# A language-model tower: tokens spread by TensorE, attention rows normalised as rows, top two on all tiles at once, rank one-hots in fours

**Profile.** One profiled execution on the slowest core, in us unless ns is written; L12 is line 12 of the kernel. 1 busy time (PEld: TensorE's weight loads), 2 busy tenths in 40 slices (PEclk: granted clock), 3 DMA queues, 4 the chain that ended last, 5 costly groups with the idle time before them and its releaser, 6 DMA issues. The chain is left out here.

```text
span 1245.6 us, 28296 instructions
## 1 busy us (share of the span) xinstructions
PE 995.2 (80%) x6425; PEld 862.9 (69%) x6425; DVE 993.4 (80%) x2849; ACT 653.0 (52%) x1824; POOL 815.3 (65%) x1162
## 2 busy tenths in 40 slices
PE   0048866699997112599999999999999999996887
PEld 0013645689997001578899999999999999996565
DVE  3353888467777676289999999999999999997897
ACT  1035220155554123177777777777777777773443
POOL 0030110367773775189999999999999999996353
PEclk9999955599999555599999999999999999998899
DMA  5251110499996344000000000000000000000233
GB/s 133 90 151 52 38 35 0 150 328 339 328 345 226 98 131 131 7 18 21 21 17 16 22 16 16 19 19 16 16 22 17 16 19 19 16 16 5 68 95 107
DMA packets 86447, 99.67 MB, mean 80 GB/s; under 512 B 9570, under 2 KB 70860, under 8 KB 85868
## 3 DMA queue, kind: packets, MB, share of 16 engines
q1 hardware_dynamic: 81612, 89.44, 22.4%
q0 software_dynamic: 4800, 9.84, 3.2%
HBM read 29.76 MB, written 24.90 MB: 44 GB/s over the span
## 5 line engine op out<-in xcount | busy, mean ns | idle before, releaser
L1487 DVE SCALAR_TENSOR_TENSOR late<-bank,tap_col,late 128x255 f32<-128x255 f32 (+2 forms) x384 | 154.9, 473 | 0.0
L520 POOL DMA_INDIRECT early<-xd,slot_row x82 | 79.1, 965 | 81.3 <-DVE slot_row L1341 62.4
L1477 DVE SCALAR_TENSOR_TENSOR late<-bank,tap_col,late 128x255 f32<-128x255 f32 (+2 forms) x192 | 92.1, 480 | 13.2 <-ACT late L1125 8.6
L601 POOL TENSOR_TENSOR late<-late 128x512 f32<-128x512 f32 x64 | 81.9, 1280 | 6.8 <-DVE late L1532 3.9
L520 POOL DMA_INDIRECT early<-yd,pos_u x68 | 64.4, 948 | 29.6 <-issue 17.4
L781 PE MATMUL bank<-ident,early 128*128 128x128 f32 x34 | 15.6, 460 | 80.9 <-ACT xT L1064 66.1
L756 PE MATMUL bank<-down_w,early 128*128 128x128 f32 x656 | 79.6, 275 | 0.0
L1041 ACT ACTIVATE early<-bank,up_w 128x256 f32<-128x256 f32 x164 | 68.7, 474 | 19.4 <-PE bank L746 19.4
L756 PEld LDWEIGHTS bank<-down_w,early 128*128 128x128 f32 x656 | 76.5, 192 | 0.0
L643 POOL TENSOR_TENSOR late<-arena,trib_bc 128x512 f32<-128x512 f32 x32 | 42.9, 1344 | 49.9 <-DVE late L1574 47.1
L746 PE MATMUL bank<-x_hi,up_w 128*128 128x256 f32 x328 | 70.1, 296 | 2.4 <-DMA up_w<-arena 2.4
(11 more groups left out here) (286 smaller groups left out, 3511.2 us busy)
## 6 DMA issues: line engine op xcount, KB each, us to landing
up_w<-arena SPq DMA_DIRECT2D x41, 514.0 KB
down_w<-arena SPq DMA_DIRECT2D x41, 448.0 KB, 4.6
out<-late SPq DMA_DIRECT2D x32, 256.0 KB, 2.3
rows_r<-sd SPq DMA_DIRECT2D x64, 102.0 KB
yd<-early SPq DMA_DIRECT2D x41, 128.0 KB, 4.3
arena<-in_x SPq DMA_DIRECT2D x8, 544.0 KB
sd<-up_w SPq DMA_DIRECT2D x34, 128.0 KB, 1.8
late<-late SPq DMA_DIRECT2D x64, 64.0 KB, 1.9
```

The lines of the kernel that those rows point to most:

```text
L520: g.indirect_dma_start(out=dst, out_offset=None, in_=src, in_offset=bass.IndirectOffsetOnAxis(ap=rows, axis=0)).then_inc(S[sem], 16)
L601: g.tensor_tensor(gated, y[:, s], zs[:, s], ALU.mult).then_inc(S["k_gt"], 1)
L1477: v.scalar_tensor_tensor(out=acc[:, s, 2, j:T], in0=P_BC[:, 0:T - j], scalar=tap_col[:, 2, TAPS - 1 - j:TAPS - j], in1=acc[:, s, 2, j:T], ...
L1487: v.scalar_tensor_tensor(out=acc[:, s, n, j:T], in0=P_X[:, n * T:(n + 1) * T - j], scalar=tap_col[:, n, TAPS - 1 - j:TAPS - j], in1=acc[:, ...
```

**Starting point.**

| | us |
|---|---|
| median of 3 runs | 1244.65 (1244.36 to 1245.69) |
| the profiled execution | 1247.58 |
| its span | 1245.6 |
| PE busy | 995.2 (80%) |
| DVE busy | 993.4 (80%) |
| POOL busy | 815.3 (65%) |
| ACT busy | 653.0 (52%) |

**Computes.**

```python
h = _L0_tok_ref(x, L0_tok_embed_weight, 512)          # embedding rows, D = 128
h = h + _L0_attn_ref(_layernorm(h), attn_w)           # softmax(tanh(q W k)) over the 256 positions
h = h + _L0_ffn_ref(_layernorm(h), router_w, ...)     # 8 experts, each row goes to its top two
h = h + _L1_attn_ref(_layernorm(h), ...)              # state-space scan, 4 heads, chunks of 64
h = h + _L1_ffn_ref(_layernorm(h), ...)               # two lower-triangular products with a gelu
```

**Change tried.** Five things change, all in the first part.

- `x` is copied once, to 64 partitions (`tok_i`), cast to fp32r (`tok_r`), and PE spreads it: for each sequence a product with one column of the unit matrix `sel_r`, read 68 times, writes its 256 ids to 68 partitions of a bank. DVE compares two sequences at a time out of the bank. The counts of the first 40 sequences are summed by ACT (`accum_out`), the other 24 by one reduce of DVE. The weight transposes stand after step 23 of the 32 on PE.
- The embedding is centred first (`embc`), so that the attention rows come out centred (`crows`). POOL squares them (`csq`) and adds the mean back for `h1rows`; DVE sums the squares of a row, ACT takes the root, DVE inverts four values a partition and multiplies (`xrows`). The rows are stored as they are to `xd`; they are transposed once, for the logits, which PE makes from `hT`. The loop of normalising and routing, with its means by products and its transposing back, is gone. The loops are written out, and four buffers (`row_st0` to `row_st3`) hold the rows that SP stores.
- The top two are found on all 34 tiles at once, by maximum, comparison and a descending count `rev8` that picks the first of equals.
- The rank one-hots are built for two tiles and both choices in one instruction, in fp32r (`row_id` is centred to fit), in x_hi, x_lo and up_w.
- POOL's rounding of w1 and SP's loads for the experts (`ld_ffn`) no longer wait for the tokens.

```diff
+    sp.dma_start(tok_i, x).then_inc(S["tok_ld"], 16)
     att = [(emb_sb[:, :], emb), (attn_sb[:, :], attn_w)]
     for dst, src in att:
         sp.dma_start(dst, src).then_inc(S["ld_att"], 16)
-    for n in range(TOKN):
-        sp.dma_start(tok[:, n], bc_rows(x[n * TOKB:(n + 1) * TOKB, :], V)).then_inc(S[f"tok_ld{n}"], 16)
     sp.dma_start(w1_sb, w1.rearrange("e d f -> d e f")).then_inc(S["ld_w1"], 16)
...
+    for k in range(B // GA + 1):
+        q, p = k % 4, (k - 1) % 4
+        if k < B // GA:
+            sp.wait_ge(S["at_h"], k + 1)
+            sp.dma_start(hd.rearrange("(b v) d -> v b d", v=V)[:, k * GA:(k + 1) * GA, :], h1rows[:, q]).then_inc(S[f"row_st{q}"], 16)
+        if k >= 1:
+            sp.wait_ge(S["at_x"], k)
+            sp.dma_start(xd.rearrange("(b v) d -> v b d", v=V)[:, (k - 1) * GA:k * GA, :], xrows[:, p]).then_inc(S[f"row_st{p}"], 16)
...
     pool.wait_ge(S["ld_w1"], 16)
-    pool.wait_ge(S["tok_used"], B // TOKB)
...
+    pool.wait_ge(S["e_ln"], 1)
+    for k in range(B // GA):
+        q, s, c = k % 4, k % 2, k % 3
+        pool.wait_ge(S["at_c"], k + 1)
+        wait_past(pool, "at_ss", k - 1)
+        g.tensor_tensor(csq[:, s], crows[:, c], crows[:, c], ALU.mult).then_inc(S["at_sq"], 1)
+        wait_past(pool, f"row_st{q}", 32 * (k // 4))
+        g.tensor_tensor(h1rows[:, q].rearrange("v j d -> v (j d)"), crows[:, c].rearrange("v j d -> v (j d)"),
+                        stat[0:V, 6:7].to_broadcast([V, GA * D]), ALU.add).then_inc(S["at_h"], 1)
...
+    pe.wait_ge(S["tok_r"], 1)
+    for n in range(B // 2):
+        wait_past(pe, "tok_used", n - 3)
+        for b in range(2 * n, 2 * n + 2):
+            last = mm(bank[4 + n % 4][0:V, (b % 2) * T:(b % 2 + 1) * T], sel_r[:, b:b + 1].to_broadcast([B, V]), tok_r, start=True, stop=True)
+        last.then_inc(S["tok_b"], 1)
+        if n == 23:
+            pe.wait_ge(S["ld_rout"], 16 * N_ROUT)
+            for c in range(4):
+                last = t.transpose(bank[0][:, c * P:(c + 1) * P], win_rows[:, c, :], ident[:, :])
+            last.then_inc(S["w_tr"], 1)
...
+    pe.wait_ge(S["e_cnta"], 2 * COUNT_DVE)
+    pe.wait_ge(S["tok_used"], B // 2)
     mm(bank[4][0:V, 0:B], expT[:, :], counts[:, :], start=True, stop=True).then_inc(S["e_den"], 1)
...
+    def logits_of(k):
+        pe.wait_ge(S["at_s"], k + 1)
+        for n in range(k * GA * V // P, (k + 1) * GA * V // P):
+            last = mm(bank[0][:, n * E:(n + 1) * E], hT[:, n * P:(n + 1) * P], router_sb[:, :], start=True, stop=True)
+        last.then_inc(S["r_lg"], 1)
+    for k in range(B // GA + 4):
+        if k < B // GA:
             pe.wait_ge(S["at_w"], k + 1)
-            wait_past(pe, "at_h", k - 1)
-            mm(bank[r][0:V, :], expT[:, :], weighted[:, r].rearrange("p j d -> p (j d)"),
+            wait_past(pe, "at_c", k - 1)
+            mm(bank[5 + k % 2][0:V, :], expT[:, :], weighted[:, k % 2].rearrange("p j d -> p (j d)"),
                start=True, stop=True).then_inc(S["at_num"], 1)
...
+        if 0 <= k - 3 < B // GA:
+            pe.wait_ge(S["at_x"], k - 2)
+            wait_past(pe, "at_s", k - 4)
             for j in range(GA):
-                last = t.transpose(bank[3 - r][:, j * V:(j + 1) * V], h1rows[:, 1 - r, j, :], ident[0:V, 0:V])
+                last = t.transpose(bank[(3, 7)[(k - 3) % 2]][:, j * V:(j + 1) * V], xrows[:, (k - 3) % 4, j, :], ident[0:V, 0:V])
             last.then_inc(S["at_t"], 1)
...
+        if k >= 4:
+            if k == 4:
+                pe.wait_ge(S["w_trc"], 3)
+            logits_of(k - 4)
...
-            last = mm(bank[4][:, 0:NSL], lo_hot[:, q % HOT, :], hi_row[:, q % HOT, :],
+            last = mm(bank[4][:, 0:NSL], lo_hot[c % 2][:, j, :], hi_row[:, q % HOT, :],
...
+    for n in COUNT_ACT:
+        act.wait_ge(S["tok_used"], n + 1)
+        for b in range(2 * n, 2 * n + 2):
+            wait_past(act, "e_cnta", b - 3)
+            a.activation(unused[:, b % 4, :], onehot[:, b, :], ACT.Copy, accum_out=counts[:, b:b + 1]).then_inc(S["e_cnta"], 1)
     act.wait_ge(S["e_cnt"], 1)
...
+    act.wait_ge(S["e_cnta"], 2 * COUNT_DVE)
+    for k in range(B // GA + 3):
+        if k < B // GA:
             wait_past(act, "at_num", k - 1)
             for j in range(GA):
-                last = a.activation(weighted[:, r, j, :], lne[:, :], ACT.Copy, scale=counts[:, bass.ds(k * GA + j, 1)])
+                last = a.activation(weighted[:, k % 2, j, :], lne[:, :], ACT.Copy, scale=counts[:, k * GA + j:k * GA + j + 1])
             last.then_inc(S["at_w"], 1)
...
+        if 0 <= k - 1 < B // GA:
+            act.wait_ge(S["at_ss"], k)
+            a.activation(sdv_h[:, (k - 1) % 4, :], ssq[:, (k - 1) % 4, :], ACT.Sqrt, bias=eps_ln[0:V, :], scale=1.0 / D).then_inc(S["at_sd"], 1)
+        if k >= 3:
+            act.wait_ge(S["at_t"], k - 2)
+            a.copy(hT[:, (k - 3) * GA * V:(k - 2) * GA * V], bank[(3, 7)[(k - 3) % 2]][:, 0:GA * V]).then_inc(S["at_s"], 1)
...
+    dve.wait_ge(S["const_ok"], 16)
+    dve.wait_ge(S["tok_ld"], 16)
+    v.tensor_copy(tok_r, tok_i).then_inc(S["tok_r"], 1)
+    for n in range(B // 2):
+        dve.wait_ge(S["tok_b"], n + 1)
+        v.tensor_scalar(onehot[:, 2 * n:2 * n + 2, :].rearrange("v b t -> v (b t)"), bank[4 + n % 4][0:V, :], vocab[:, :], None,
+                        ALU.is_equal).then_inc(S["tok_used"], 1)
+    dve.wait_ge(S["tok_used"], B // 2)
+    v.tensor_reduce(counts[:, 2 * COUNT_DVE:B], onehot[:, 2 * COUNT_DVE:B, :], AX.X, ALU.add).then_inc(S["e_cnt"], 1)
+    dve.wait_ge(S["e_den"], 1)
+    v.reciprocal(rden[:, :], bank[4][0:V, 0:B]).then_inc(S["e_rden"], 1)
...
+    for k in range(B // GA + 2):
+        if k < B // GA:
             dve.wait_ge(S["at_num"], k + 1)
-            wait_past(dve, "at_t", k - 1)
-            wait_past(dve, f"row_st{r}", 16 * m)
+            wait_past(dve, "at_h", k - 2)
+            wait_past(dve, "at_x", k - 2)
             for j in range(GA):
...
+                last = v.scalar_tensor_tensor(out=crows[:, k % 3, j, :], in0=bank[5 + k % 2][0:V, j * D:(j + 1) * D],
+                                              scalar=rden[:, k * GA + j:k * GA + j + 1], in1=embc[:, :], op0=ALU.mult, op1=ALU.add)
+            last.then_inc(S["at_c"], 1)
+        if k >= 2:
+            q = (k - 2) % 4
+            dve.wait_ge(S["at_sd"], k - 1)
+            v.reciprocal(rstd_h[:, q, :], sdv_h[:, q, :]).then_inc(S["at_rs"], 1)
+        if 0 <= k - 1 < B // GA:
+            dve.wait_ge(S["at_sq"], k)
+            v.tensor_reduce(ssq[:, (k - 1) % 4, :], csq[:, (k - 1) % 2], AX.X, ALU.add).then_inc(S["at_ss"], 1)
+        if k >= 2:
+            dve.wait_ge(S["at_rs"], k - 1)
+            wait_past(dve, f"row_st{q}", 32 * ((k - 2) // 4))
+            wait_past(dve, "at_t", k - 5)
+            v.tensor_tensor(xrows[:, q], crows[:, (k - 2) % 3], rstd_h[:, q, :].unsqueeze(2).to_broadcast([V, GA, D]), ALU.mult).then_inc(S["at_x"], 1)
+    def each(ap):
+        return ap.unsqueeze(2).to_broadcast([P, NTILE, E])
+    every = rev8[:, :].unsqueeze(1).to_broadcast([P, NTILE, E])
+    dve.wait_ge(S["r_lg"], B // GA)
     dve.wait_ge(S["w1_cut"], 2)
+    link(v.tensor_copy(logits[:, :, :].rearrange("p n e -> p (n e)"), bank[0][:, 0:NTILE * E]))
     for s in range(TOPK):
-        last = v.tensor_tensor(pick[:, s], every, idxs[:, :, s].unsqueeze(2).to_broadcast([P, NTILE, E]), ALU.is_equal)
-    link(last)
+        link(v.tensor_reduce(top_v[:, s, :], logits[:, :, :], AX.X, ALU.max))
+        link(v.tensor_tensor(score[:, 0], logits[:, :, :], each(top_v[:, s, :]), ALU.is_equal))
+        link(v.tensor_tensor(score[:, 1], score[:, 0], every, ALU.mult))
+        link(v.tensor_reduce(first[:, s, :], score[:, 1], AX.X, ALU.max))
+        link(v.tensor_tensor(pick[:, s], every, each(first[:, s, :]), ALU.is_equal))
+        if s == 0:
+            link(v.scalar_tensor_tensor(out=logits[:, :, :], in0=pick[:, s], scalar=-3.0e38, in1=logits[:, :, :], op0=ALU.mult, op1=ALU.add))
+    v.tensor_tensor(gdiff[:, :], top_v[:, 1, :], top_v[:, 0, :], ALU.subtract).then_inc(S["r_gd"], 1)
...
-    for c in range(NTILE * TOPK // 4):
+    for c in range(NTILE // 2):
+        o, n = 4 * (c % 2), 2 * c
+        def four(ap, width):
+            return ap.rearrange("p (s n) w -> p s n w", s=TOPK) if width is None else ap.unsqueeze(3).to_broadcast([P, TOPK, 2, width])
         wait_past(dve, "x_hotu", c - 1)
...
+        v.tensor_tensor(four(lo_hot[c % 2], None), count_lo.unsqueeze(1).unsqueeze(1).to_broadcast([P, TOPK, 2, P]),
+                        four(pos[:, :, 2, n:n + 2], P), ALU.is_equal)
+        v.tensor_tensor(four(hi_hot[:, o:o + 4, :], None), count_hi.unsqueeze(1).unsqueeze(1).to_broadcast([P, TOPK, 2, NSL]),
+                        four(pos[:, :, 1, n:n + 2], NSL), ALU.is_equal).then_inc(S["x_hit"], 1)
+        dve.wait_ge(S["x_hit"], c + 1)
+        v.tensor_tensor(four(hi_row[:, o:o + 4, :], None), four(hi_hot[:, o:o + 4, :], None),
```

(13 more changed lines are left out.)

199 lines of the change are left out of this document (47 added, 152 removed).

**Estimate beforehand.** The first part bounds the kernel, with no single engine filling any stretch. Gains of 33.5 (tokens), 15.4 (attention to logits), 2.55 (top two) and 7.2 (one-hots) sum to 58.65 us, giving 1188.9 profiled and 1186.0 median, range 1170 to 1200.

**Effect.** Change in run time: -4.7%.

The changed kernel takes 1187.47 us (median of 4 runs) against 1245.17 for the kernel before, measured again beside it. The ratio is 0.9533, 95% interval 0.9515 to 0.9552. One of the four was disturbed (1243.3 us, at a lower clock of TensorE) and is left out of the ratio; the other three lie between 1186.8 and 1187.5. The profiled execution took 1186.8 us, its span 1185.0. The prediction was 1186.0, range 1170 to 1200.

What follows compares the result with a forecast made beforehand.

Steps and rivals of the forecast that it cites:

- What bounds it, and that the rest is untouched: Whole kernel: the first gather waits for the first part's last value; the 1012.5 us after it stay as before.
- The queue freed, ld_rout at 22.5: Token stretch: without the 24 us queue block the weights land at 22.5 instead of 44.6, last compare at 30.9.
- Compares 690 ns, 0.61 apart: Token stretch: 32 DVE compares out of a bank, 19.5 us, DVE setting the pace; counts ready at 37.5 against 71.0.
- A trip of 5.75 us a group: Attention loop: one ACT-PE-DVE-ACT round paid per group; stretch 92.4 us against 107.8, gain 15.4.
- DVE's product 0.62: Attention loop: DVE's multiplication into xrows takes 0.62 us, within 2.4 us of DVE work per group.
- First gather near 174.5: End of the first part: first gather at 174.5 instead of 233.1, after gains of 58.65 us.
- Profiled 1188.9, median 1186.0: Whole kernel: profiled execution 1188.9 us; median 1186.0, carrying over the old 2.93 us difference between the two.
- Late loads: Rival, token stretch: SP stays blocked on router_sb, weights land at 44.6; +22, 1208 us; chance 0.08.
- Upper clock in the attention: Rival, attention: TensorE rises from 1.2 to 2.4 GHz, each product saves 0.86 us; 1172 us; chance 0.08.
- PE pacing the compares: Rival, token stretch: PE sets the compares' pace, 0.86 us each instead of 0.61; +8, 1194 us; chance 0.10.
- No trip: Rival, attention: waits overlap, so a group takes 3.1 us instead of paying the round; 1149 us; chance 0.06.
- Clock of the expert part: Rival, after the first gather: TensorE stays at the lower clock, adding up to 133 us; 1319 us; chance 0.02.

Runs made afterwards that it cites:

- e10: The changed kernel with e9's reordering, ACT counting 56 sequences instead of 40, and weight transposes after the last token product: 1144.35 us, ratio 0.9206.
- e9: e1 with ACT's copy to hT also one group later (group k-4 instead of k-3): 1151.26 us, ratio 0.9260.
- e12: The changed kernel with four broadcast copies of x put back ahead of w1 and the weights, no engine's work needing them: 1207.6 us, ratio 0.9706.
- e8: The changed kernel with the last 8 of 32 compares reading an SBUF copy made by ACT instead of the bank: 1184.24 us in a single run.
- e1: The changed kernel with the root of group k-2 instead of k-1 behind the scaling of group k on ACT: 1162.39 us, ratio 0.9347.
- e11: e10 with DVE's product placed before its reduce instead of behind it: 1153.39 us, ratio 0.9272.

**Why the prediction was right, step by step.**

- *What bounds it, and that the rest is untouched.* Shown. 59.6 of the 60.6 us lie ahead of the last value of the first part. The other 1.0 is within what that stretch varies by in these kernels: from the first gather to the end it is 1006.9 in e10, 1010.6 in the change, 1012.3 in e9, with the same code.
- *The queue freed, ld_rout at 22.5.* The lead is shown by e12. The landing itself is not in the trace, since nothing waited for it: it came before PE asked, at 22.27. Of my 1.7 us for the transposes 1.62 is left. The other 1.7 us, which I had added for a landing at 22.5 (29.2 to 30.9), never came.
- *Compares 690 ns, 0.61 apart.* Mis-sized: 738 ns, 0.66 apart, so 1.6 us more for the 32. By source and not by operation was right, as e8 shows. The Trainium skill (VectorE: DVE Perf Modes, "Why PSUM operands drop a tier") says that an operand in PSUM leaves fp32 at one element a cycle; the runs agree in the direction, 482 against 738 ns. Start at 8.34 instead of 8.0 and reduce 6.55 instead of 6.7: counts ready at 37.8, not 37.5. That these lie so close is luck: the 1.6 us of the slower compares stand in for the 1.7 us of the late landing.
- *A trip of 5.75 us a group.* Right in its links, 5.62 measured, and e1 and e9 show it as cause: the same work in another order on ACT takes 4.07, then 3.10 us. From start to start in the rows above: scaling 1.33 (forecast 1.42 with its hop), product 2.01 (2.05), fused operations and reciprocal 1.13 (1.13), reduce 0.69 (0.77), root 0.20 (0.10), copy 0.26 (0.28). The first fused operation came at +3.45 instead of 3.75. The 12 trips thus took 1.6 us less, and what follows the reduce of group 14 took 6.6 us (122.74 to 129.3) instead of 5.6, so the two misses partly cancel: sum 91.5 instead of 92.4.
- *DVE's product 0.62.* Wrong: 1.05 us, since POOL's squares hold it off. It cost nothing, because the product is off the trip; DVE stood 2.84 us a group. In e9 and e10, where DVE and PE are near each other, it would count, and in e11 it does. The row for POOL had no DVE instruction of two SBUF inputs beside it that I had looked at, so the prediction had no term for it.
- *Top two 6.3, counts and ranks 10.15.* As forecast.
- *One-hots, 1.575 a chunk.* 1.545 measured: 27.8 instead of 28.1.
- *First gather near 174.5.* 174.4, but this agreement to 0.1 us is partly a slip of mine: the sum 233.1 - 58.65 gives the last value, which came at 173.5, and the gather starts 0.9 to 1.0 us after it in both kernels (234.1 before). The gain of the first part was 59.6, so 0.95 more than forecast.
- *Profiled 1188.9, median 1186.0.* Profiled 1186.8, so 2.1 too high: 0.95 from the first part, 1.0 from the rest, 0.2 around the span. The median is 1187.47, 1.5 above the forecast. The profiled execution before lay 2.93 above its median, the one after 0.67 below: I carried over a difference that belongs to an execution, not to the kernel.
- *Rivals.* Late loads: not so, and priced by e12. Upper clock in the attention: it stayed at the lower level (1.97 us for two passes), and did so in e9 with PE busy 36.10 of 37.22 us. The Trainium skill (TensorE: Matmul & The Clock Gate, "The HAM clock gate") says that activity releases the clock; these rows disagree, and they decide. PE pacing the compares: no, DVE's rows follow without a gap. No trip: not in the change, but e9 is that kernel, 1151.3 us against 1149 worked out. Clock of the expert part: no loss. By the durations of PE's products the rise comes at 188.5 us in the change, 14.1 after the first gather, and at 247.3 before, 13.2 after it. The granted clock can't be used for this, because it reads 1.00 from the start of each trace up to its first fall (about 155 us in the kernel before), also where the durations are those of the lower level. The same product of 128 columns shows it, in the kernel before:

```profile
131.17 0.67 PE L718 MATMUL bank<-ident,early 128*128 128x128 f32 x2
...
165.28 0.67 PE L718 MATMUL bank<-ident,early 128*128 128x128 f32 x2
...
174.62 0.41 PE L718 MATMUL bank<-ident,early 128*128 128x128 f32 x2
```

The column reads 1.00 around the first (128 to 132 us), 0.50 around the second (164 to 168) and 0.93 around the third (172 to 176). The first two ran at the lower level, the third at the upper. In the change it reads 1.00 throughout the first part, so it says nothing of the level there.
